# The ternary feed-forward stage on pairs of hidden tiles

## The chip, the cores and the metric

The program runs on one core of a Trainium2 chip. The metric is the device time of one execution in microseconds, less being better. The core has TensorE (matmuls into PSUM), VectorE, ScalarE, GpSimd and SyncE, which run their own instruction streams and meet at semaphores.

## The reference

The program is a small vision tower on 16 images of 256 rows of 256 values (4096 rows): a wavelet tokenizer, an attention layer, a mixture of experts, a recurrent time-mix layer, a channel-mix layer, and last a ternary feed-forward layer. The change touches only the last one. On rows x (after a layer norm) it computes:

```
def ternary_linear(x, w):
    alpha = mean(abs(w))
    w_t   = sign(w) * (abs(w) > 0.5 * alpha)          # -1, 0 or 1
    rms   = sqrt(sum(x * x, -1)) / sqrt(d)
    return (x / (rms + 1e-8)) @ w_t.T
h = h + ternary_linear(gelu(ternary_linear(layernorm(h), w_up)), w_down)   # w_up 1024 x 256, w_down 256 x 1024
```

The division by the rms of the 1024 hidden values is a scale per row, so the kernel applies it after the second product; it needs the sum of squares of the hidden values of each row.

## The kernel before

`ternary_stage` turns the two weights into ternary ones and then runs over NB = 8 blocks of 512 rows. Hidden units lie on partitions: a block has NH = 8 hidden tiles j of 128 units by 512 columns. Values that are multiplied on TensorE are split into a high part, rounded to the matmul's format, and a low part, the rest, and both are multiplied.

One block i is, for each hidden tile j:

- TensorE, `up(i, j)` (L2488): four matmuls of 512 columns into one of two PSUM tiles `p_u`. It waits for the Gelu that read that PSUM tile two tiles ago, and at j = 0 for both `x_lo` halves of the block.
- ScalarE, L2569: Gelu from PSUM into a ring of four `act_out` tiles; then, one tile behind, `high` (L2555) copies a tile to `hid_hi`.
- VectorE, L2644: the square of the tile into a ring of four `squares` tiles; then, one tile behind, `low` (L2624) subtracts `hid_hi` from the tile into `hid_lo`.
- GpSimd, L2600 and L2603: adds the squares up into one tile `squares_sum`; its first add of a block waits until TensorE's `sums` have read the block before.
- TensorE, `down(i, j - 3)` (L2499): eight matmuls of 256 columns into `p_y`, LAG = 3 tiles behind `up`, as soon as `hid_lo` is there.

Between these stand once a block: `transposes(i+1, kt)` on TensorE at j = 0 and 3 (the next block's normalized rows into `p_t`), `rows(i+1, kt)` on ScalarE at j = 1 and 4 (`p_t` to `x_hi`, L2549), `rows_low(i+1, kt)` on VectorE at j = 2 and 5 (L2620), the normalized rows `xn` of block i+2 on VectorE at j = 5 (L2616), `sums(i-1)` on TensorE at j = 4 (L2513: the column sums of `squares_sum` by matmuls against ones), `root_mean(i-1)` on ScalarE at j = 5 (L2561; root and Gelu lie in different function tables, so a table is loaded before it and another before the next Gelu), and `results(i-1)` on VectorE at j = 7 (L2628 to L2635: rms + eps, reciprocal, and h updated from `p_y`). SyncE stores a block of h when it is updated.

The order on each engine is written out by hand in its `body`; an engine takes its instructions in that order, and semaphores (`s_...`) are what it waits on.

Of the kernel before, what the change touches and what calls it, by code (L numbers as in the profile page):

```python
# [12 lines left out]
F32 = mybir.dt.float32  # L13
F32R = mybir.dt.float32r
ALU = mybir.AluOpType
ACT = mybir.ActivationFunctionType
AX = mybir.AxisListType

P = 128
B, S, D = 16, 256, 256  # L20
KT = D // P
NT = B * S // P
BT = 4
NB = NT // BT
BLK = BT * P
# [6 lines left out]
LAG = 2  # L32
# [2327 lines left out]
def ternary_stage(chip, a, out):  # L2360
# [4 lines left out]
    NH = 4 * D // P  # L2365
    LAG = 3
    RING = 4
    with ExitStack() as ctx:
        def sb(name, shape, dt=F32):
            return ctx.enter_context(nc.sbuf_tensor(name, shape, dt))  # L2370
# [4 lines left out]
        sem = stage_semaphores(nc, ctx)  # L2375
# [61 lines left out]
        xn = sb("xn3", [P, BT, D])  # L2437
        act_out = sb("act_out", [P, RING, BLK])
        squares = sb("squares", [P, RING, BLK])
        acc = sb("squares_sum", [P, BLK])  # L2440
# [14 lines left out]
        s_sq = sem("gelu_squared")  # L2455
# [4 lines left out]
        s_dn = [sem(f"down3_applied{j}") for j in range(NH)]  # L2460
# [4 lines left out]

        with nc.Block() as block:
# [8 lines left out]
            def _(pe):  # L2478
                def transposes(i, kt, first=False):
                    if kt == 0:  # L2480
                        pe.wait_ge(s_xn, BT * (i + 1))
                    if kt or not first:
                        pe.wait_ge(s_xl, KT * i + kt)
                    for t in range(BT):
                        mm = pe.transpose(p_t[:, t * P:(t + 1) * P], xn[:, t, kt * P:(kt + 1) * P], chip.ident[:, :])  # L2485
                    mm.then_inc(s_tr, 1)
# [12 lines left out]
                def down(i, j, parity):  # L2499
                    pe.wait_ge(s_hl, NH * i + j + 1)  # L2500
                    for t in range(BT):

                        y = p_y[parity][:, t]
                        pe.matmul(y, hid_hi[:, j, t * P:(t + 1) * P], w_down[:, j], start=(j == 0 and t % 2 == 0), stop=False, skip_group_check=True)  # L2504
                        mm = pe.matmul(y, hid_lo[:, j, t * P:(t + 1) * P], w_down[:, j], start=False, stop=(j == NH - 1), skip_group_check=True)  # L2505
                    mm.then_inc(s_dn[j], 1)

                def sums(i, first=False):
                    pe.wait_ge(s_ac, (NH - 1) * (i + 1))
                    if not first:  # L2510
                        pe.wait_ge(s_rt, i)
                    for t in range(BT):
                        mm = pe.matmul(p_s[:, t:t + 1], acc[:, t * P:(t + 1) * P], ones[:, 0:1], start=(t == 0), stop=(t == BT - 1), skip_group_check=True)  # L2513
                    mm.then_inc(s_ss, 1)

                def body(i, parity, first=False, second=False, last=False):
                    for j in range(NH):
                        up(i, j, first)
                        if j == LAG and not first and not second:
                            pe.wait_ge(s_h, BT * (i - 1))  # L2520
                        if j >= LAG:
                            down(i, j - LAG, parity)
                        elif not first:
                            down(i - 1, NH + j - LAG, 1 - parity)
                        if j == 0 and not last:
                            transposes(i + 1, 0)
                        if j == 3 and not last:
                            transposes(i + 1, 1)
                        if j == 4 and not first:
                            sums(i - 1, second)  # L2530

                for kt in range(KT):
                    transposes(0, kt, first=True)
# [7 lines left out]
                for j in range(NH - LAG, NH):  # L2541
                    down(NB - 1, j, 1)
                sums(NB - 1)

            @block.scalar
            def _(act):
# [4 lines left out]
                def high(i, j, first):  # L2551
                    act.wait_ge(s_ge, NH * i + j + 1)
                    if not first:
                        act.wait_ge(s_dn[j], i)
                    act.activation(hid_hi[:, j], act_out[:, j % RING], ACT.Copy).then_inc(s_hh, 1)  # L2555
# [7 lines left out]
                def body(i, first=False, second=False, last=False):  # L2563
                    for j in range(NH):
                        act.wait_ge(s_up, NH * i + j + 1)
                        if j >= RING or not first:
                            act.wait_ge(s_hl, NH * i + j - RING + 1)
                            act.wait_ge(s_sq, NH * i + j - RING + 1)
                        act.activation(act_out[:, j % RING], p_u[j % 2][:, :], ACT.Gelu).then_inc(s_ge, 1)  # L2569
                        if j:  # L2570
                            high(i, j - 1, first)
                        elif not first:
                            high(i - 1, NH - 1, second)
                        if j == 1 and not last:
                            rows(i + 1, 0)
                        if j == 4 and not last:
                            rows(i + 1, 1)
                        if j == 5 and not first:
                            root_mean(i - 1, second)
# [8 lines left out]
                high(NB - 1, NH - 1, False)  # L2588
                root_mean(NB - 1)

            @block.gpsimd
            def _(pool):
                def body(i, first=False):

                    for j in range(1, NH):
                        pool.wait_ge(s_sq, NH * i + j + 1)
                        if j == 1:
                            if not first:
                                pool.wait_ge(s_ss, i)
                            pool.tensor_tensor(acc[:, :], squares[:, 0], squares[:, 1], ALU.add).then_inc(s_ac, 1)  # L2600
                        else:
                            pool.wait_ge(s_ac, (NH - 1) * i + j - 1)
                            pool.tensor_tensor(acc[:, :], acc[:, :], squares[:, j % RING], ALU.add).then_inc(s_ac, 1)  # L2603

                body(0, first=True)
                with pool.Fori(1, NB, 1) as i:
                    body(i)

            @block.vector
            def _(dve):  # L2610
                def rows(i, first=False):
                    if not first:
                        dve.wait_ge(s_tr, KT * i)
                    for t in range(BT):
                        tile = ds(BT * i + t, 1)
                        dve.tensor_scalar(xn[:, t:t + 1], chip.h[:, tile], chip.mv[:, tile, 0], scale[:, tile], ALU.subtract, ALU.mult).then_inc(s_xn, 1)  # L2616
# [5 lines left out]
                def low(i, j):  # L2622
                    dve.wait_ge(s_hh, NH * i + j + 1)
                    dve.tensor_tensor(hid_lo[:, j], act_out[:, j % RING], hid_hi[:, j].bitcast(F32), ALU.subtract).then_inc(s_hl, 1)  # L2624

                def results(i, parity):
# [5 lines left out]
                    dve.wait_ge(s_dn[NH - 1], i + 1)  # L2632
# [4 lines left out]
                def body(i, parity, first=False, ahead=2):  # L2637
                    for j in range(NH):
                        dve.wait_ge(s_ge, NH * i + j + 1)
                        if j >= RING:  # L2640
                            dve.wait_ge(s_ac, (NH - 1) * i + max(j - RING, 1))
                        elif not first:
                            dve.wait_ge(s_ac, (NH - 1) * i + j - RING + 1)
                        dve.tensor_tensor(squares[:, j % RING], act_out[:, j % RING], act_out[:, j % RING], ALU.mult).then_inc(s_sq, 1)  # L2644
                        if j:
                            low(i, j - 1)
                        elif not first:
                            low(i - 1, NH - 1)
                        if j == 2 and ahead >= 1:
                            rows_low(i + 1, 0)  # L2650
                        if j == 5 and ahead >= 1:
                            rows_low(i + 1, 1)
                        if j == 5 and ahead >= 2:
                            rows(i + 2)
                        if j == 7 and not first:
                            results(i - 1, 1 - parity)

                rows(0, first=True)
                for kt in range(KT):
                    rows_low(0, kt)  # L2660
                rows(1)
                body(0, 0, first=True)
                with dve.Fori(0, NB // 2 - 2, 1) as n:
                    body(2 * n + 1, 1)
                    body(2 * n + 2, 0)
                body(NB - 3, 1)
                body(NB - 2, 0, ahead=1)
                body(NB - 1, 1, ahead=0)
                low(NB - 1, NH - 1)
# [104 lines left out]
```

## Time and profile before

| | us |
|---|---|
| median of 3 runs (2211.91 to 2213.23) | 2212.11 |
| the profiled execution | 2205.89 |
| its span, first to last instruction | 2204.1 |
| TensorE, VectorE, ScalarE, GpSimd busy in the span | 1624.6, 1593.7, 991.7, 575.1 |
| mean granted TensorE clock in the span (1 is 2.4 GHz) | 0.884 |

The profile shows one execution. Its times count from the start of the span. Busy time adds up the durations of an engine's instructions; TensorE's matmuls are pipelined, so the start-to-start time of two of them is a better price than the duration. `PEclk` is the clock that TensorE was granted in a stretch, as a share of 2.4 GHz; it has two levels, 1.00 and 0.50. A row of a timeline may merge several equal instructions (x4), and in square brackets it gives the idle time of the engine ahead of it and what ended it.

### The profile page before, as it was taken

The numbers are of one execution on the slowest core, as the hardware profiler recorded it, in microseconds if no ns is written. First come the engines' busy times: TensorE is split into PE (matmuls) and PEld (weight loads), VectorE is DVE, ScalarE is ACT, GpSimd is POOL, SyncE is SP. The second block draws the span as 40 slices with busy tenths as digits, with TensorE's granted clock in tenths as the row PEclk, the third lists the DMA queues.
The fourth block names the chain that finished last, engine by engine and source line by source line (L and its number), as shares of the span: only waits on it lengthen the run. The fifth ranks groups of instructions, "written<-read, shape, count | busy, mean of one in ns | idle before, by whom it ended". The sixth has DMA issues, their size and how long they took to land. (4 is left out here: it accounts for less than half of the span.)

```text
span 2204.1 us, 31009 instructions
## 1 busy us (share of the span) xinstructions
PE 1624.6 (74%) x9824; PEld 1399.2 (63%) x9824; DVE 1593.7 (72%) x3110; ACT 991.7 (45%) x1701; POOL 575.1 (26%) x427
## 2 busy tenths in 40 slices
PE   0036666362669986999999999919997499984876
PEld 0035555352558776999999999904554487773665
DVE  8957999753458774677777777747998477766787
ACT  0017676122234442444444444417885444543554
POOL 0204344202720001233333333210000133312553
PEclk9987777555789997999999999959998799996999
DMA  4230000012677878443635243330000100001001
GB/s 135 100 103 1 0 0 0 30 51 81 125 193 267 248 270 329 112 120 70 210 72 143 44 140 99 81 105 0 0 0 0 43 1 0 0 0 40 20 19 39
DMA packets 102256, 181.52 MB, mean 82 GB/s; under 512 B 27184, under 2 KB 81200, under 8 KB 97536
## 3 DMA queue, kind: packets, MB, share of 16 engines
q1 hardware_dynamic: 85120, 159.59, 22.0%
q0 software_dynamic: 17024, 20.53, 5.4%
q8 instruction: 59, 0.97, 0.2%
q14 instruction: 53, 0.43, 0.1%
HBM read 267.31 MB, written 70.14 MB: 153 GB/s over the span
## 5 line engine op out<-in xcount | busy, mean ns | idle before, releaser
L110 PE MATMUL p_r<-xs_hi,w_r 128*128 128x256 f32 x1248 | 355.6, 285 | 1.4 <-DVE xs_lo L1605 1.4
L112 PE MATMUL p_r<-xs_hi,w_r 128*128 128x256 f32 x1248 | 352.1, 282 | 0.0
L111 PE MATMUL p_r<-xs_lo,w_r 128*128 128x256 f32 x1248 | 352.0, 282 | 0.0
L110 PEld LDWEIGHTS p_r<-xs_hi,w_r 128*128 128x128 f32 x1248 | 236.1, 189 | 1.8 <-DVE xs_lo L1605 1.8
L111 PEld LDWEIGHTS p_r<-xs_lo,w_r 128*128 128x128 f32 x1248 | 236.2, 189 | 0.0
L112 PEld LDWEIGHTS p_r<-xs_hi,w_r 128*128 128x128 f32 x1248 | 236.0, 189 | 0.0
L1483 POOL DMA_INDIRECT h_acc<-y_out,slot_token x78 | 127.1, 1630 | 357.4 <-ACT y_out L1567 291.0
L1579 ACT ACTIVATE lin_r<-p_r,b 128x256 f32<-128x256 f32 x312 | 130.2, 468 | 149.7 <-issue 131.1
L1834 PE MATMUL p_j<-xa,wm_f 128*128 128x512 f32 (+1 forms) x384 | 170.1, 601 | 0.9 <-ACT gate L1918 0.9
L110 PE MATMUL p_s<-x_hi,w_hi_s 128*128 (+1 forms) x256 | 108.4, 423 | 71.1 <-PEq L1237 43.2
L1632 DVE SCALAR_TENSOR_TENSOR g_r<-p_r,b,lin_r 128x256 f32<-128x256 f32 x156 | 68.3, 480 | 107.9 <-ACT lin_r L1579 107.9
L1475 POOL DMA_INDIRECT x_in<-token_rows,slot_token x78 | 79.1, 1014 | 253.8 <-POOLq L1220 220.2
L2285 POOL TENSOR_TENSOR xk_lo<-mixed,xk_hi 128x512 f32 x16 | 22.3, 1415 | 428.5 <-ACT xk_hi L2234 428.5
L1834 PEld LDWEIGHTS p_j<-xa,wm_f 128*128 128x128 f32 x384 | 73.4, 193 | 89.2 <-issue 88.9
L111 PE MATMUL p_s<-x_lo,w_hi_s 128*128 (+1 forms) x256 | 106.4, 415 | 0.0
L112 PE MATMUL p_s<-x_hi,w_lo_s 128*128 (+1 forms) x256 | 106.2, 415 | 0.0
L110 PEld LDWEIGHTS p_s<-x_hi,w_hi_s 128*128 128x128 f32 x256 | 52.3, 204 | 84.8 <-issue 54.9
L1641 DVE SCALAR_TENSOR_TENSOR li_r<-p_r,b,lin_r 128x256 f32<-128x256 f32 x156 | 68.4, 480 | 49.9 <-ACT lin_r L1579 49.9
L1316 POOL DMA_INDIRECT slot_list<-choice_pair,choice_slot x64 | 69.4, 1085 | 132.6 <-POOLq L1237 113.4
L2334 DVE TENSOR_TENSOR sqr<-pos 128x512 f32<-128x512 f32 x64 | 55.8, 872 | 59.6 <-ACT pos L2255 59.1
L2504 PE MATMUL p_y<-w_down,hid_hi 128*128 128x256 f32 x256 | 67.2, 295 | 34.7 <-DVE hid_lo L2624 34.4
L1362 DVE TENSOR_TENSOR chunk<-chunk 128x1280 fp32r<-128x1280 f32 x32 | 47.6, 1488 | 60.0 <-ACT chunk L1338 60.0
(392 smaller groups left out, 5083.6 us busy)
## 6 DMA issues: line engine op xcount, KB each, us to landing
w_r<-w_split SPq DMA_DIRECT2D x78, 2048.0 KB
w_r<-w_split SPq DMA_DIRECT2D x39, 1024.0 KB
w_split<-chunk SPq DMA_DIRECT2D x32, 1024.0 KB, 6.0
chunk<-in_w SPq DMA_DIRECT2D x32, 512.0 KB, 3.8
w_split<-chunk SPq DMA_DIRECT2D x32, 256.0 KB, 6.3
b<-in_b_out SPq DMA_DIRECT2D x39, 128.0 KB, 2.0
h<-in_x SPq DMA_DIRECT2D x4, 1024.0 KB, 5.9
h_rows<-h SPq DMA_DIRECT2D x4, 1024.0 KB, 3.9
```

Of the source, the lines that this page charges most:

```text
L110: pe.matmul(out, w_hi, m_hi, start=(first and k == 0), stop=False)
L111: pe.matmul(out, w_hi, m_lo, start=False, stop=False)
L112: mm = pe.matmul(out, w_lo, m_hi, start=False, stop=(last and k == n - 1))
L1316: pool.indirect_dma_start(scratch["slots"], bass.IndirectOffsetOnAxis(ap=route.slot[:, c, t:t + 1], axis=0), route.pair[:, c, t], None).th ...
L1475: pool.indirect_dma_start(x_in[:, n % RING, t], None, scratch["xn"], bass.IndirectOffsetOnAxis(ap=route.token[:, RT * listed(n) + t, 0:1], ...
L1483: pool.indirect_dma_start(scratch["h_acc"], bass.IndirectOffsetOnAxis(ap=route.token[:, RT * listed(n) + t, 0:1], axis=0), y_out[:, n % RI ...
L1579: act.activation(lin[:, hf, c], p1[hf][:, c], ACT.Identity, bias=b13[:, parity, 4 * (2 * t + c) + 2 * hf:4 * (2 * t + c) + 2 * hf + 1]).th ...
L1632: dve.scalar_tensor_tensor(out=g[:, c], in0=p3[0][:, c], scalar=bias(t, c, 1), in1=lin[:, 0, c], op0=ALU.add, op1=ALU.mult).then_inc(s_st, 1)
L1641: dve.scalar_tensor_tensor(out=li[:, c], in0=p3[1][:, c], scalar=bias(t, c, 3), in1=lin[:, 1, c], op0=ALU.add, op1=ALU.mult).then_inc(s_st, 1)
L1834: mm = pe.matmul(p_j[n % 4][:, :], w_f[:, k, shifted, v, m * P:(m + 1) * P], ring_block(x_ring, k, i, 1 - shifted), start=(k == 0 and shif ...
L2334: dve.tensor_tensor(sqr[:, j % 2], pos[:, j % 2], pos[:, j % 2], ALU.mult).then_inc(s_sq, 1)
L2504: pe.matmul(y, hid_hi[:, j, t * P:(t + 1) * P], w_down[:, j], start=(j == 0 and t % 2 == 0), stop=False, skip_group_check=True)
```

## The change

The loop goes over NPR = 4 pairs q of hidden tiles instead of 8 tiles. Gelu and `up` stay at single tiles of 512 columns; `high`, `low`, the squares and the adds go over a pair, 1024 columns, in one instruction. The squares of pairs 0, 2 and 3 are made on ScalarE (`Square`), that of pair 1 on VectorE; the adds move from GpSimd to VectorE (`add_squares`), and GpSimd has no work left in this stage. The sum of squares has two halves of 512 columns, which `sums` adds up with twice the matmuls, and two copies by the block's parity; `xn` has two copies as well, and `act_out` and `squares` hold all four pairs. `down` goes over a pair and trails by LAG = 2 pairs. The steps that stand once a block are placed anew: TensorE has transposes at pairs 0 and 2 and `sums` at pair 1; ScalarE has `rows` at pairs 1 and 3 and `root_mean` at pair 2; VectorE has `xn` at pair 0, `rows_low` at pairs 1 and 3 and `results` at pair 3. Of the lines taken out only a few are shown, as they stand in the listing above:

```diff
@@ -2363,8 +2363,7 @@
-    LAG = 3
-    RING = 4
+    LAG = 2
...
+        NPR = NH // 2
+        xn = sb("xn3", [P, 2, BT, D])
+        act_out = sb("act_out", [P, NPR, 2, BLK])
+        squares = sb("squares", [P, NPR, 2, BLK])
+        acc = sb("squares_sum", [P, 2, 2, BLK])
...
+                def down(i, q, parity):
+                    pe.wait_ge(s_hl, NPR * i + q + 1)
+                    for j in (2 * q, 2 * q + 1):
+                        for t in range(BT):
+                            y = p_y[parity][:, t]
+                            pe.matmul(y, hid_hi[:, j, t * P:(t + 1) * P], w_down[:, j], start=(j == 0 and t % 2 == 0), stop=False, skip_group_check=True)
+                            mm = pe.matmul(y, hid_lo[:, j, t * P:(t + 1) * P], w_down[:, j], start=False, stop=(j == NH - 1), skip_group_check=True)
+                    mm.then_inc(s_dn[q], 1)
+                def sums(i, parity, first=False):
+                    pe.wait_ge(s_ac, (NPR - 1) * (i + 1))
                     if not first:
                         pe.wait_ge(s_rt, i)
                     for t in range(BT):
...
+                        for half in range(2):
+                            mm = pe.matmul(p_s[:, t:t + 1], acc[:, parity, half, t * P:(t + 1) * P], ones[:, 0:1], start=(t == 0 and half == 0),
+                                           stop=(t == BT - 1 and half == 1), skip_group_check=True)
                     mm.then_inc(s_ss, 1)
 
                 def body(i, parity, first=False, second=False, last=False):
...
+                    for q in range(NPR):
+                        up(i, 2 * q, first)
+                        up(i, 2 * q + 1, first)
+                        if q == LAG and not first and not second:
                             pe.wait_ge(s_h, BT * (i - 1))
...
+                        if q >= LAG:
+                            down(i, q - LAG, parity)
                         elif not first:
...
+                            down(i - 1, NPR + q - LAG, 1 - parity)
+                        if q == 0 and not last:
+                            transposes(i + 1, 1 - parity, 0)
+                        if q == 2 and not last:
+                            transposes(i + 1, 1 - parity, 1)
+                        if q == 1 and not first:
+                            sums(i - 1, 1 - parity, second)
 
...
+                def gelus(i, q, first):
+                    if not first:
+                        act.wait_ge(s_hl, NPR * (i - 1) + q + 1)
+                    if q == 1 and not first:
+                        act.wait_ge(s_sqd, i)
+                    for j in range(2):
+                        act.wait_ge(s_up, NH * i + 2 * q + j + 1)
+                        act.activation(act_out[:, q, j], p_u[j][:, :], ACT.Gelu).then_inc(s_ge, 1)
+                def high(i, q, first):
+                    act.wait_ge(s_ge, NH * i + 2 * q + 2)
+                    if not first:
+                        act.wait_ge(s_dn[q], i)
+                    act.activation(hid_hi[:, 2 * q:2 * q + 2], act_out[:, q], ACT.Copy).then_inc(s_hh, 1)
+                def square(i, q, first):
+                    if not first:
+                        act.wait_ge(s_ac, (NPR - 1) * (i - 1) + max(q, 1))
+                    act.activation(squares[:, q], act_out[:, q], ACT.Square).then_inc(s_sqa, 1)
 
...
+                    for q in range(NPR):
+                        gelus(i, q, first)
+                        high(i, q, first)
+                        if q != 1:
+                            square(i, q, first)
+                        if q == 1 and not last:
                             rows(i + 1, 0)
...
+                        if q == 2 and not first:
+                            root_mean(i - 1, second)
+                        if q == 3 and not last:
                             rows(i + 1, 1)
...
 
...
-            @block.gpsimd
-            def _(pool):
...
+                def low(i, q):
+                    dve.wait_ge(s_hh, NPR * i + q + 1)
+                    dve.tensor_tensor(hid_lo[:, 2 * q:2 * q + 2], act_out[:, q], hid_hi[:, 2 * q:2 * q + 2].bitcast(F32), ALU.subtract).then_inc(s_hl, 1)
+                def square(i):
+                    dve.wait_ge(s_ge, NH * i + 4)
+                    if not isinstance(i, int) or i:
+                        dve.wait_ge(s_ac, (NPR - 1) * i)
+                    dve.tensor_tensor(squares[:, 1], act_out[:, 1], act_out[:, 1], ALU.mult).then_inc(s_sqd, 1)
+                def add_squares(i, q, parity, early=False):
+                    if q == 1:
+                        if not early:
+                            dve.wait_ge(s_ss, i - 1)
+                        dve.wait_ge(s_sqa, (NPR - 1) * i + 1)
+                        dve.wait_ge(s_sqd, i + 1)
+                        dve.tensor_tensor(acc[:, parity], squares[:, 0], squares[:, 1], ALU.add).then_inc(s_ac, 1)
+                    else:
+                        dve.wait_ge(s_sqa, (NPR - 1) * i + q)
+                        dve.wait_ge(s_ac, (NPR - 1) * i + q - 1)
+                        dve.tensor_tensor(acc[:, parity], acc[:, parity], squares[:, q], ALU.add).then_inc(s_ac, 1)
 
...
+                def body(i, parity, first=False, early=False, ahead=2):
+                    for q in range(NPR):
+                        low(i, q)
+                        if q == 0 and ahead >= 2:
+                            rows(i + 2, parity)
+                        if q == 1:
+                            square(i)
+                        if q:
+                            add_squares(i, q, parity, early)
+                        if q == 1 and ahead >= 1:
                             rows_low(i + 1, 0)
...
+                        if q == 3 and ahead >= 1:
                             rows_low(i + 1, 1)
...
+                        if q == 3 and not first:
                             results(i - 1, 1 - parity)
 
...
```

## Rows read from the trace of the kernel before

**Rows 1.** Windows: stretch, length, busy of PE, PEld, DVE, ACT, POOL, PEclk, DMA share.

```profile
2013.70:2031.38 17.68, 16.02 (x80) 13.65 (x81) 13.22 (x21) 9.34 (x18) 8.35 (x5) 0.84 0.00 1
2031.38:2167.03 135.65, 109.44 (x675) 92.12 (x673) 111.70 (x162) 75.84 (x127) 72.82 (x43) 0.99 0.06 20
2167.03:2204.09 37.06, 21.84 (x138) 18.58 (x136) 26.28 (x38) 14.02 (x23) 13.37 (x9) 0.90 0.13 43
```

**Rows 2.** Waits from 2015 to the end: total us, times, longest.

```profile
POOL squares_sum L2600 <- PE p_s L2513: 57.1, 7, 9.2
...
PE p_y L2504 <- DVE hid_lo L2624: 34.4, 26, 2.5
...
DVE squares L2644 <- POOL squares_sum L2600: 25.3, 7, 3.7
```

**Rows 3.** Timeline of GpSimd and VectorE: start, duration, instruction.

```profile
2090.93 6.86 POOL L2603 TENSOR_TENSOR squares_sum<-squares_sum,squares 128x512 f32<-128x512 f32 x4
...
2093.20 1.77 DVE L2644 TENSOR_TENSOR squares<-act_out 128x512 f32<-128x512 f32 x1
...
2105.64 0.69 DVE L2644 TENSOR_TENSOR squares<-act_out 128x512 f32<-128x512 f32 x1
```

**Rows 4.** Groups of 1024 columns: count, busy us, mean ns, idle before.

```profile
L1903 ACT ACTIVATE keep_add<-part 128x1024 f32<-128x1024 f32 x16 | 16.7, 1042 | 0.0
...
L1263 DVE TENSOR_TENSOR w_lo_s<-raw_s,w_hi_s 128x1024 fp32r<-128x1024 f32 x5 | 6.1, 1226 | 26.4 <-ACT w_hi_s L1257 26.4
```

**Rows 5.** Timeline of ScalarE in blocks 1 and 4.

```profile
2037.57 0.60 ACT L2569 ACTIVATE act_out<-p_u 128x512 f32<-128x512 f32 x1 [0.29 <-PE p_u L2496]
...
2038.06 0.62 ACT L2555 ACTIVATE hid_hi<-act_out 128x512 fp32r<-128x512 f32 x1
...
2114.33 1.28 ACT L2561 ACT_TABLE_LOAD   x1
...
2117.11 0.60 ACT L2569 ACTIVATE act_out<-p_u 128x512 f32<-128x512 f32 x1
```

**Rows 6.** Timeline of TensorE in blocks 1 and 7.

```profile
2036.42 0.40 PE L2495 MATMUL p_u<-xt_hi,w_up 128*128 128x512 f32 x1
...
2037.37 0.28 PE L2504 MATMUL p_y<-w_down,hid_hi 128*128 128x256 f32 x1
...
2040.64 0.66 PE L2485 MATMUL p_t<-ident,xn 128*128 128x128 f32 x4 [0.28 <-DVE xt_lo L2620]
...
2042.08 0.28 PE L2504 MATMUL p_y<-w_down,hid_hi 128*128 128x256 f32 x1
...
2043.03 0.95 PE L2513 MATMUL p_s<-ones,squares_sum 128*128 128x1 f32 x8
...
2044.85 0.28 PE L2504 MATMUL p_y<-w_down,hid_hi 128*128 128x256 f32 x1
...
2184.68 0.39 PE L2504 MATMUL p_y<-w_down,hid_hi 128*128 128x256 f32 x1 [2.16 <-DVE hid_lo L2624]
```

**Rows 7.** Windows around waits of TensorE, columns as in the first group.

```profile
657.40:661.20 3.80, 0.03 (x1) 0.00 (x0) 3.80 (x10) 0.60 (x2) 0.00 (x0) 0.93 0.61 151
...
661.20:664.10 2.90, 2.86 (x13) 2.89 (x14) 2.19 (x4) 1.85 (x3) 0.00 (x0) 0.50 0.93 364
...
792.40:797.20 4.80, 4.76 (x17) 4.38 (x18) 3.99 (x7) 2.37 (x3) 0.00 (x0) 0.50 0.88 336
...
2162.60:2165.90 3.30, 3.30 (x12) 3.01 (x13) 3.30 (x4) 1.02 (x2) 2.58 (x2) 0.50 0.00 0
...
2184.00:2186.00 2.00, 1.32 (x10) 1.27 (x11) 2.00 (x2) 1.69 (x3) 1.68 (x2) 1.00 0.03 8
```

**Rows 8.** Timeline of VectorE at the end of the stage.

```profile
2197.85 0.17 DVE L2628 TENSOR_SCALAR rms<-rms 128x4 f32<-128x4 f32 x1 [2.69 <-ACT rms L2561]
...
2198.27 1.66 DVE L2635 SCALAR_TENSOR_TENSOR h<-p_y,rms,h 128x256 f32<-128x256 f32 x4
```

**Rows 9.** Group of the squares on ScalarE in the attention stage.

```profile
L616 ACT ACTIVATE sq<-p_j,b_f 128x512 f32<-128x512 f32 x48 | 33.1, 690 | 48.5 <-PE p_j L112 46.5
```

More of the change, by code:

```diff
@@ L2435, in _ @@
                     n += 3
[L2437 to L2440, printed above, removed]
+        NPR = NH // 2
[3 more added lines that the diff above has]
+        acc = sb("squares_sum", [P, 2, 2, BLK])
         hid_hi = sb("hid3_hi", [P, NH, BLK], F32R)
@@ L2454, in ternary_stage @@
         s_ge = sem("gelu_ready")
-        s_sq = sem("gelu_squared")
+        s_sqa = sem("gelu_squared_on_act")
+        s_sqd = sem("gelu_squared_on_dve")
         s_ac = sem("squares_added")
@@ L2459, in ternary_stage @@
         s_ss = sem("squares_summed")
-        s_dn = [sem(f"down3_applied{j}") for j in range(NH)]
+        s_dn = [sem(f"down3_applied{q}") for q in range(NPR)]
         s_rt = sem("rms_ready")
@@ L2478, in _, with transposes @@
             def _(pe):
-                def transposes(i, kt, first=False):
+                def transposes(i, parity, kt, first=False):
                     if kt == 0:
@@ L2484, in transposes @@
                     for t in range(BT):
-                        mm = pe.transpose(p_t[:, t * P:(t + 1) * P], xn[:, t, kt * P:(kt + 1) * P], chip.ident[:, :])
+                        mm = pe.transpose(p_t[:, t * P:(t + 1) * P], xn[:, parity, t, kt * P:(kt + 1) * P], chip.ident[:, :])
                     mm.then_inc(s_tr, 1)
@@ L2497, in up @@
                     mm.then_inc(s_up, 1)
[L2499 to L2509, printed above, removed]
+                def down(i, q, parity):
[8 more added lines that the diff above has]
+                    pe.wait_ge(s_ac, (NPR - 1) * (i + 1))
                     if not first:
@@ L2512, in sums @@
                     for t in range(BT):
-                        mm = pe.matmul(p_s[:, t:t + 1], acc[:, t * P:(t + 1) * P], ones[:, 0:1], start=(t == 0), stop=(t == BT - 1), skip_group_check=True)
+                        for half in range(2):
+                            mm = pe.matmul(p_s[:, t:t + 1], acc[:, parity, half, t * P:(t + 1) * P], ones[:, 0:1], start=(t == 0 and half == 0),
+                                           stop=(t == BT - 1 and half == 1), skip_group_check=True)
                     mm.then_inc(s_ss, 1)
                 def body(i, parity, first=False, second=False, last=False):
-                    for j in range(NH):
-                        up(i, j, first)
-                        if j == LAG and not first and not second:
+                    for q in range(NPR):
+                        up(i, 2 * q, first)
+                        up(i, 2 * q + 1, first)
+                        if q == LAG and not first and not second:
                             pe.wait_ge(s_h, BT * (i - 1))
-                        if j >= LAG:
-                            down(i, j - LAG, parity)
+                        if q >= LAG:
+                            down(i, q - LAG, parity)
                         elif not first:
[L2524 to L2530, printed above, removed]
+                            down(i - 1, NPR + q - LAG, 1 - parity)
[5 more added lines that the diff above has]
+                            sums(i - 1, 1 - parity, second)
                 for kt in range(KT):
-                    transposes(0, kt, first=True)
+                    transposes(0, 0, kt, first=True)
                 body(0, 0, first=True)
@@ L2540, in _ @@
                 body(NB - 1, 1, last=True)
-                for j in range(NH - LAG, NH):
-                    down(NB - 1, j, 1)
-                sums(NB - 1)
+                for q in range(NPR - LAG, NPR):
+                    down(NB - 1, q, 1)
+                sums(NB - 1, 1)
             @block.scalar
@@ L2549, in rows @@
                     act.activation(ring_block(x_hi, kt, i), by_image(p_t[:, :]), ACT.Copy).then_inc(s_xh, 1)
-                def high(i, j, first):
-                    act.wait_ge(s_ge, NH * i + j + 1)
+                def gelus(i, q, first):
                     if not first:
-                        act.wait_ge(s_dn[j], i)
-                    act.activation(hid_hi[:, j], act_out[:, j % RING], ACT.Copy).then_inc(s_hh, 1)
+                        act.wait_ge(s_hl, NPR * (i - 1) + q + 1)
[13 more added lines that the diff above has]
+                    act.activation(squares[:, q], act_out[:, q], ACT.Square).then_inc(s_sqa, 1)
                 def root_mean(i, first=False):
@@ L2563, in body @@
                 def body(i, first=False, second=False, last=False):
[L2564 to L2574, printed above, removed]
+                    for q in range(NPR):
[4 more added lines that the diff above has]
+                        if q == 1 and not last:
                             rows(i + 1, 0)
-                        if j == 4 and not last:
+                        if q == 2 and not first:
+                            root_mean(i - 1, second)
+                        if q == 3 and not last:
                             rows(i + 1, 1)
-                        if j == 5 and not first:
-                            root_mean(i - 1, second)
                 for kt in range(KT):
@@ L2587, in _, with rows @@
                 body(NB - 1, last=True)
-                high(NB - 1, NH - 1, False)
                 root_mean(NB - 1)
-            @block.gpsimd
-            def _(pool):
[L2593 to L2607, printed above, removed]
             @block.vector
             def _(dve):
-                def rows(i, first=False):
-                    if not first:
-                        dve.wait_ge(s_tr, KT * i)
+                def rows(i, parity, early=False):
+                    if not early:
+                        dve.wait_ge(s_tr, KT * (i - 1))
                     for t in range(BT):
                         tile = ds(BT * i + t, 1)
-                        dve.tensor_scalar(xn[:, t:t + 1], chip.h[:, tile], chip.mv[:, tile, 0], scale[:, tile], ALU.subtract, ALU.mult).then_inc(s_xn, 1)
+                        dve.tensor_scalar(xn[:, parity, t:t + 1], chip.h[:, tile], chip.mv[:, tile, 0], scale[:, tile], ALU.subtract, ALU.mult).then_inc(s_xn, 1)
                 def rows_low(i, kt):
@@ L2620, in rows_low @@
                     dve.tensor_tensor(ring_block(x_lo, kt, i), by_image(p_t[:, :]), ring_block(x_hi, kt, i).bitcast(F32), ALU.subtract).then_inc(s_xl, 1)
-                def low(i, j):
-                    dve.wait_ge(s_hh, NH * i + j + 1)
-                    dve.tensor_tensor(hid_lo[:, j], act_out[:, j % RING], hid_hi[:, j].bitcast(F32), ALU.subtract).then_inc(s_hl, 1)
+                def low(i, q):
[8 more added lines that the diff above has]
+                    if q == 1:
+                        if not early:
+                            dve.wait_ge(s_ss, i - 1)
[6 more added lines that the diff above has]
+                        dve.tensor_tensor(acc[:, parity], acc[:, parity], squares[:, q], ALU.add).then_inc(s_ac, 1)
                 def results(i, parity):
@@ L2631, in results @@
                     dve.wait_ge(s_rc, 2 * i + 2)
-                    dve.wait_ge(s_dn[NH - 1], i + 1)
+                    dve.wait_ge(s_dn[NPR - 1], i + 1)
                     for t in range(BT):
@@ L2635, in results @@
                         dve.scalar_tensor_tensor(out=h, in0=p_y[parity][:, t:t + 1], scalar=rms[:, t:t + 1], in1=h, op0=ALU.mult, op1=ALU.add).then_inc(s_h, 1)
[L2637 to L2649, printed above, removed]
+                def body(i, parity, first=False, early=False, ahead=2):
[8 more added lines that the diff above has]
+                        if q == 1 and ahead >= 1:
@@ L2650, in body @@
                             rows_low(i + 1, 0)
-                        if j == 5 and ahead >= 1:
+                        if q == 3 and ahead >= 1:
                             rows_low(i + 1, 1)
-                        if j == 5 and ahead >= 2:
-                            rows(i + 2)
-                        if j == 7 and not first:
+                        if q == 3 and not first:
                             results(i - 1, 1 - parity)
-                rows(0, first=True)
+                rows(0, 0, early=True)
@@ L2659, in _ @@
                 for kt in range(KT):
                     rows_low(0, kt)
-                rows(1)
-                body(0, 0, first=True)
-                with dve.Fori(0, NB // 2 - 2, 1) as n:
+                rows(1, 1, early=True)
+                body(0, 0, first=True, early=True)
+                body(1, 1, early=True)
+                with dve.Fori(1, NB // 2 - 1, 1) as n:
+                    body(2 * n, 0)
                     body(2 * n + 1, 1)
-                    body(2 * n + 2, 0)
@@ L2666, in _ @@
-                body(NB - 3, 1)
                 body(NB - 2, 0, ahead=1)
                 body(NB - 1, 1, ahead=0)
-                low(NB - 1, NH - 1)
                 results(NB - 1, 1)
```

## The prediction

> **What bounds the kernel now.** I began with the windows of the last stage and its waits, then read its timeline engine by engine. The stage's eight blocks are 190.4 us of a span of 2204.1: 17.68 for block 0, 135.65 for blocks 1 to 6 (22.6 each), 37.06 from the start of block 7 to the end [rows 1]. No engine fills them: TensorE is busy 109.4 of the 135.65, VectorE 111.7, ScalarE 75.8, and the clock is granted at 0.99. The order of waits says why [rows 2]: GpSimd waits 57.1 us for TensorE's `sums` matmuls before it may overwrite the one `squares_sum`; VectorE waits 25.3 us for GpSimd's first add; TensorE waits 34.4 us for `hid_lo`. So block i+1 cannot go on squaring until block i has been summed, and the low halves behind that square come late. Beside GpSimd's run of adds from 2090.93, a VectorE operation of 512 columns takes 1.77 us; at 2105.64, with GpSimd idle until 2112, the same one takes 0.69 [rows 3]. That loop is the bound, not throughput.
>
> **What goes.** GpSimd's 56 adds, the wait for `squares_sum` (two copies now) and the operations of 1.77 us. VectorE per block becomes 4 `low`, 1 square and 3 adds of 1024 columns at 1.23 each [rows 4], hence 1.13 from start to start if 0.1 of each overlaps its successor, 9.0 us; with 2 `rows_low` (0.69, as any other of 512 columns), 4 `rows` and `results` about 14 us. It stops being a limit. ScalarE gains 3 squares: 8 Gelus at 0.49, 7 operations of 1024 columns at 0.93 (1.04 long [rows 4], 0.11 overlapped, as a Gelu of 0.60 lets the next begin after 0.49 [rows 5]), two `xt_hi` and the two table loads, 14 to 15 us.
>
> **TensorE per block.** One `up` takes 0.95, one `down` 0.95, a set of four transposes 0.49 more than the `up` behind it, the eight `sums` matmuls 0.87 more than theirs [rows 6]. `sums` now covers two halves, sixteen matmuls, 1.74. In all 15.2 + 0.98 + 1.74 = 17.9 us. If that were the bound, a block would lose 4.7 us.
>
> **What is late next.** It is not, because a step moved. `up(i+1,0)` needs the second `rows_low(i+1,1)`. Before, ScalarE copies `xt_hi` at j = 4 and VectorE subtracts at j = 5, three tiles ahead of need. Now the transposes stand at the end of pair 2, ScalarE's copy at the end of pair 3, behind `high` and `square` of that pair, and VectorE's subtraction behind `low` and `add_squares` of pair 3. All of it starts only when the last Gelu is done. From the start of `up(i,0)`, at full clock:
> - TensorE reaches the end of up5 after six `up`, four `down`, one set of transposes and `sums`: 5.70 + 3.80 + 0.49 + 1.74 = 11.73. Gelu 5 starts 0.20 behind the last matmul's successor [rows 5, 6]: 11.93.
> - ScalarE: high 2 at 12.42, square 2 at 13.35, done 14.39; load of the root's table, root, load of Gelu's table, 2.78 [rows 5]: Gelu 6 at 17.17, long after up6 was ready. Gelu 7 17.66, high 3 18.15, square 3 19.08, `xt_hi` 20.01 to 20.6.
> - VectorE: low 3 at 19.19, add 3 at 20.32, `rows_low` 21.45 to 22.14. With 0.1 for two hand-overs between engines (an estimate) the next block starts at 22.2 to 22.3; I take 22.3.
>
> TensorE has by then been idle since 17.9, in one wait of 4.4 us per block. The other new waits cost nothing: `down` trails by two pairs and its low half is some 7 us early; the transposes of pair 2 need `rows_low(i+1,0)` at 13.6 and it is done at 12.2; `sums` reads a copy finished a block before; `results` stands behind `rows_low(i+1,1)` and TensorE asks for it 10 us later. Behind the waiting `xt_hi` copy on ScalarE stands only Gelu 0 of the next block, which needs that block anyway. SyncE's stores follow `results` as before.
>
> **The clock.** Before, TensorE's waits in blocks 1 to 6 are spread out. In the shared expert's stage the engine idled for 3.8 us from 657.4 and came back at 0.50, the lower level (1.2 GHz), for 2.9 us of work; behind another wait, up to 792.4, it worked 4.8 us at 0.50; and in blocks 1 to 6 here, 3.3 us from 2162.6 [rows 7]. One wait of 2.16 us, up to 2184.68, did not cost the clock: it stands at 1.00 in the window around its end [rows 6, 7]. The new wait of 4.4 us is longer than both waits whose length is given. Work in a low stretch takes twice as long, so a fall costs half of it: 1.45, 2.40, or 1.65 from the stretch of this very stage, which I take. It falls on up0 to up3, at the head of the chain above, so it is paid in full. (The Trainium skill, TensorE: Matmul & The Clock Gate, section HAM oscillation — how this bites in real kernels, tells of a kernel whose bursts are parted by a wait in each iteration and which pays the fall in each; by that rule every block pays, as I assume, and by the bare chain none would. The rows agree for waits of this length.)
>
> **First and last block.** Block 0 has no `down` behind its first four tiles and begins at the low clock as before (0.84 in the mean over the block [rows 1]); with two `up`, the transposes and most of the third `up` at about twice their time (1.9, 1.7, 0.7 and 1.5, an estimate from [rows 6]), up5 ends 8.7 after its start, down(0,0) 10.6; but `rows_low(1,0)` now stands behind low 1, the square and add 1, and the transposes come at 12.8; up6 and up7 end at 15.2, and the chain of pair 3 (`high`, `square`, `xt_hi`, add, `rows_low`) ends at 20.0, against 17.68: +2.3. Block 7 has no transposes: Gelu 6 at 16.7, low 3 18.8, add 3 19.9, `results(6)` to 23.2. The root's table load waited for the last `h` before and does so again, so the root is taken at 24.5, and `rms` and `h`, 2.08 from the first to the end of the last, and 4.16 from there to the end of the span [rows 8] give 31.0, against 37.06: -6.1. Before, this tail had the slow operations and single-tile steps.
>
> **Sum.** 6 x (22.3 - 22.6) = -1.9; +2.3; -6.1: -5.6 us at full clock. Seven waits between blocks, seven falls at 1.65: +11.6. Together +6.0 on the profiled execution (2205.89, span 2204.09), so 2211.9; the median of the runs is 6.2 above that execution, and the same change on 2212.11 gives 2218.1.
>
> **Rivals.**
> 1. The clock holds in the waits (the faster side). Place: the first `up` pairs of each block; price: all 11.6 back, -5.6, 2206.5. It decides if fewer than three to four of seven waits end at 0.50 (5.6 / 1.65 = 3.4). For it: the 2.16 us wait that held; against it: the new wait is twice that and the one of 3.8 us fell.
> 2. The falls come, but half of each low stretch passes while TensorE still waits: in the wait of 3.8 us the mean clock is 0.93, so it fell before the wait was over [rows 7]. Price 0.8 each, 5.8 in all: +0.2, 2212.3. Against it: 2.9 us of work at 0.50 were left even so.
> 3. Each fall is as long as the longest: 7 x 2.40 = 16.8, +11.2, 2223.3.
> 4. Square is no member of Gelu's table. ScalarE would load tables around it; the loads ahead of square 2 and square 3 lie on the chain, about 1.3 each, 2.6 a block, some 20 us: 2238. Against it: 48 squares in the attention stage stand with no table load on their line, where the loads for root and Gelu are rows of their own [rows 5, 9]. (The Trainium skill, ScalarE: Activation LUTs, section Table sets: the hidden batching unit, lists relu, copy, identity and abs as present in every set and does not name Square there; by the letter of that list this rival would hold, and the trace of before, where Square ran among functions other than Gelu, cannot refute it.)
> 5. The change does not free VectorE: operations stay at 1.77. Against it: 0.69 with GpSimd idle [rows 3]. It would add 2 us to the chain; I give it no chance of its own.
>
> **How the numbers follow.** Forecast 0.52 with its own range of 2214 to 2223; rival 1 0.13; rival 2 and chains shorter than mine by 0.5 us a block 0.18; rival 3 0.13; rival 4 0.04. About 0.2% (4.4 us) is what a measurement of this kernel tells from no change: under 2207.7 is faster, over 2216.5 slower. The forecast lies 1.6 us above that line and gives a third of its chance below it. Slower: 0.35 + 0.13 + 0.04 and a rest, 0.55; same 0.30; faster 0.15. The range runs from the clock that holds (2206.5) to the longest falls with 0.4 us a block of error in the chain (2226).
>
> **What would show it.** Right: no GpSimd and no 1.77 us operation in the stage; block starts 23.5 to 24.5 apart; TensorE's longest wait at line `up`, for `rows_low`, 4 to 5 us in each block; PEclk 0.50 right behind it; add 3 between square 3 and `rows_low`; two table loads a block. Wrong: block starts near 22.3 with the clock at 1.00 (rival 1); a third table load (rival 4); a wait at `down` or before `sums` (the chain is another); or `rows_low` ahead of add 3.

## The result, and the profile after

The change makes the kernel slower: 2220.6 us (2215.4 to 2224.3, 10 runs) against 2210.3 (2207.4 to 2213.2, 10 runs), a ratio of 1.0045 with a 95% interval of 1.0034 to 1.0056, which is 7.5 to 12.4 us. 2218.1 was forecast.

The two profiled spans, 2204.1 and 2222.5, differ by more than the stage does. In the profile after, block 0 starts 10.5 us later (2024.23 against 2013.70), and nothing ahead of it was changed; over all the profiles of this study that start lies anywhere from 2013.7 to 2027.9. So everything below is read from the stage alone, from the first `up` of block 0 to the end of the span: 190.4 us before, 198.3 after, +7.9 (forecast: +6.0).

The windows of the stage after, split at the starts of blocks 0, 1 and 7 (columns as in [rows 1]):

```profile
2024.23:2044.61 20.38, 15.43 (x73) 12.61 (x73) 13.17 (x18) 13.01 (x18) 0.00 (x0) 0.87 0.00 1
2044.61:2189.70 145.09, 117.46 (x721) 105.65 (x721) 80.51 (x111) 92.75 (x120) 0.00 (x0) 0.92 0.06 19
2189.70:2222.50 32.80, 24.46 (x160) 22.32 (x160) 15.31 (x26) 15.96 (x20) 0.00 (x0) 0.87 0.14 48
```

Against [rows 1]: block 0 takes 20.4 instead of 17.7, blocks 1 to 6 take 145.1 instead of 135.7, 24.2 each in the mean, and the tail 32.8 instead of 37.1. VectorE is busy 80.5 us in the middle row, not 111.7, GpSimd not at all; TensorE's clock is 0.92, not 0.99. The waits of blocks 1 to 6 and of the start of block 7, as in [rows 2] with total, count and longest:

```profile
DVE hid_lo L2616 <- ACT hid_hi L2566: 63.1, 24, 3.9
ACT act_out L2560 <- PE p_u L2494: 51.2, 36, 3.8
PE p_u L2493 <- DVE xt_lo L2612: 30.5, 7, 4.6
```

All three waits of [rows 2] are gone from these blocks. VectorE waits for ScalarE, ScalarE for TensorE, and TensorE for one thing only: `xt_lo` at the first `up` of a block, seven times, 4.6 us at the longest. The end of one block and the start of the next, ScalarE, VectorE and TensorE in turn (timeline: start, duration, instruction):

```profile
2104.85 0.60 ACT L2560 ACTIVATE act_out<-p_u 128x512 f32<-128x512 f32 x1 [0.34 <-PE p_u L2494]
2105.48 1.06 ACT L2566 ACTIVATE hid_hi<-act_out 128x1024 fp32r<-128x1024 f32 x1
2106.45 1.04 ACT L2571 ACTIVATE squares<-act_out 128x1024 f32<-128x1024 f32 x1
2107.51 1.28 ACT L2577 ACT_TABLE_LOAD   x1
...
2110.28 1.09 ACT L2560 ACTIVATE act_out<-p_u 128x512 f32<-128x512 f32 x2
2111.40 1.06 ACT L2566 ACTIVATE hid_hi<-act_out 128x1024 fp32r<-128x1024 f32 x1
2112.36 1.04 ACT L2571 ACTIVATE squares<-act_out 128x1024 f32<-128x1024 f32 x1
2113.31 0.58 ACT L2551 ACTIVATE xt_hi<-p_t 128x512 f32 x1
```

```profile
2112.49 1.23 DVE L2616 TENSOR_TENSOR hid_lo<-act_out,hid_hi 128x1024 fp32r<-128x1024 f32 x1 [3.56 <-ACT hid_hi L2566]
2113.63 1.22 DVE L2634 TENSOR_TENSOR squares_sum<-squares_sum,squares 128x1024 f32<-128x1024 f32 x1
2114.77 0.68 DVE L2612 TENSOR_TENSOR xt_lo<-p_t,xt_hi 128x512 fp32r<-128x512 f32 x1
```

```profile
2110.68 0.28 PE L2504 MATMUL p_y<-w_down,hid_lo 128*128 128x256 f32 x1
2115.58 0.79 PE L2493 MATMUL p_u<-xt_hi,w_up 128*128 128x512 f32 x1 [4.62 <-DVE xt_lo L2612]
2116.17 0.63 PE L2494 MATMUL p_u<-xt_lo,w_up 128*128 128x512 f32 x1
```

Read them downward: Gelu 5 at 2104.85, `high` and `square` of pair 2, the two table loads with the root between, Gelus 6 and 7, `high`, `square` and at last `xt_hi`; on VectorE `low`, the add and only then `xt_lo`, which ends at 2115.45; TensorE, idle since 2110.96, starts 0.13 later. Its first matmul takes 0.79 and the next 0.63, where one of 512 columns took 0.40 in [rows 6]. The windows around that wait show the clock:

```profile
2106.00:2110.90 4.90, 4.90 (x35) 4.38 (x33) 2.36 (x2) 4.84 (x7) 0.00 (x0) 1.00 0.00 0
2110.90:2115.60 4.70, 0.08 (x2) 0.02 (x1) 3.08 (x5) 2.96 (x4) 0.00 (x0) 0.94 0.00 0
2115.60:2118.50 2.90, 2.90 (x7) 2.32 (x8) 1.80 (x5) 0.60 (x1) 0.00 (x0) 0.51 0.00 0
2118.50:2121.00 2.50, 2.50 (x22) 2.41 (x21) 0.23 (x1) 1.92 (x3) 0.00 (x0) 1.00 0.62 210
```

1.00 before the wait, 0.51 for the 2.9 us of work behind it, then 1.00 again: the same picture as [rows 7] had in another stage.

The blocks are not alike. They start at 2024.23, 2044.61, 2067.28, 2091.51, 2115.58, 2139.59, 2164.95 and 2189.70, so blocks 1 to 6 take 22.7, 24.2, 24.1, 24.0, 25.4 and 24.8. The windows of block 1 and of the work behind the waits that blocks 5 and 6 start with:

```profile
2044.61:2067.28 22.67, 18.05 (x120) 16.40 (x121) 12.12 (x16) 15.46 (x20) 0.00 (x0) 1.00 0.00 1
2139.59:2145.70 6.11, 6.11 (x20) 5.34 (x21) 2.40 (x6) 2.87 (x4) 0.00 (x0) 0.50 0.26 86
2164.95:2169.60 4.65, 4.65 (x14) 3.88 (x15) 1.85 (x6) 1.40 (x3) 0.00 (x0) 0.50 0.31 105
```

Block 1 has no fall of the clock at all; in blocks 5 and 6 TensorE works 6.1 and 4.7 us at the lower level, not 2.9.

### The profile page after: what moved, and what is told of

Same layout as the page of the kernel before. It is cut to its first block and busy times, and to the rows that moved or that the text cites. A ratio compares the mean times of both kernels' runs of the same rounds, so it can differ in the third digit from the quotient of the medians.

```text
span 2222.5 us, 30799 instructions
## 1 busy us (share of the span) xinstructions
PE 1632.3 (73%) x9888; PEld 1412.8 (64%) x9888; DVE 1551.7 (70%) x3046; ACT 1014.0 (46%) x1693; POOL 478.0 (22%) x371
## 5 line engine op out<-in xcount | busy, mean ns | idle before, releaser
L2616 DVE TENSOR_TENSOR hid_lo<-act_out,hid_hi 128x1024 fp32r<-128x1024 f32 x32 | 39.2, 1225 | 81.6 <-ACT hid_hi L2566 81.6
```

## The experiments

Two theories were to be told apart. Mine: the block is set by one wait, at the first `up` of a block (up0), on the late `rows_low(i+1,1)`, and each such wait also costs a stretch at the lower clock. Against it: the wait only shows a bound that lies elsewhere (ScalarE with its table loads, TensorE's larger `sums`, VectorE's adds), or the clock is a side effect. Ratios are to the kernel before, run on the same chip with each group; "block" is the mean of blocks 1 to 6 from each profile, "stage" as above, from the one profiled execution of each kernel. The changed kernel was measured in another group than e1 to e4, so what they give over it is read from the stage; the ratios put it higher (15 us for e2, 8 for e3, 6 for e4).

| run | ratio (95%) | block | stage |
|---|---|---|---|
| before | 1 | 22.6 | 190.4 |
| after | 1.0045 (1.0034 to 1.0056) | 24.2 | 198.3 |
| e1, rows early | 0.9848 (0.9836 to 0.9861) | 18.5 | 159.8 |
| e2, busy in the wait | 0.9977 (0.9968 to 0.9986) | 22.7 | 187.9 |
| e3, half of sums | 1.0007 (0.9997 to 1.0017) | 23.4 | 193.3 |
| e4, low before add 3 | 1.0016 (1.0005 to 1.0027) | 23.5 | 194.2 |
| e5, before with two sums | 0.9920 (0.9905 to 0.9934) | 20.3 | 175.7 |
| e8, before with late rows | 1.0111 (1.0095 to 1.0126) | 26.1 | 215.8 |
| e6, root in pair 1 | 0.9834 (0.9820 to 0.9847) | 18.4 | 156.2 |
| e7, folded sums | 0.9814 (0.9800 to 0.9827) | 17.6 | 150.5 |
| e9, low before add 2 | 0.9798 (0.9783 to 0.9813) | 17.0 | 146.5 |

**The step put back where it was early.** On the changed kernel, for ScalarE and VectorE:

```diff
-                        if q == 2 and not first:
-                            root_mean(i - 1, second)
-                        if q == 3 and not last:
+                        if q == 2 and not last:
                             rows(i + 1, 1)
+                        if q == 2 and not first:
+                            root_mean(i - 1, second)
...
-                        if q == 3 and ahead >= 1:
+                        if q == 2 and ahead >= 1:
                             rows_low(i + 1, 1)
```

> ScalarE's second copy of the next block's rows moves from the end of pair 3 to pair 2, ahead of root_mean, and VectorE's rows_low(i+1,1) from behind add 3 to behind add 2; nothing else. Theory (one wait at up0 on that step, and the clock fall behind it, cost the block): xt_hi at 14.3, rows_low done by 16.5, so up0 of the next block waits only for Gelu 6, done at 18.3; block 18.4 instead of 24.2, clock 1.00 throughout, the stage 35 to 40 us shorter: about 2182, ratio to before 0.987. Rival A (ScalarE's chain with two table loads is the bound wherever the rows stand): block stays over 22, time over 2210. Rival B (another wait takes its place, at down or before the transposes): block about 21, some 2198.

2181.5 us against 2214.8 for the kernel before on that chip. Nothing but two places changed, and the block fell from 24.2 to 18.5; ScalarE still does the same work and both table loads, which rules rival A out. The window of blocks 1 to 6 and, from its waits, the largest left on TensorE's `up` (PEld is its weight load):

```profile
2038.31:2149.58 111.27, 108.34 (x722) 98.36 (x721) 79.62 (x110) 90.15 (x119) 0.00 (x0) 1.00 0.07 24
```

```profile
PE p_u L2493 <- ACT act_out L2560: 2.9, 6, 0.5
PEld p_u L2493 <- ACT act_out L2560: 2.7, 4, 0.7
```

The clock is 1.00, TensorE is busy 108.3 of 111.3 us, and up0 now waits at most 0.5 us, for Gelu 6, as expected.

**The wait kept, TensorE kept busy in it.** On TensorE, at the end of a block:

```diff
+                        if q == 3 and not last:
+                            if not first:
+                                pe.wait_ge(s_rt, i)
+                            for _ in range(28):
+                                pe.matmul(p_s[:, 2 * P:4 * P], w_up[:, 0, 0:P], w_down[:, 0], start=True, stop=True, skip_group_check=True)
```

> 28 extra matmuls of 256 columns on TensorE at the end of each block but the last, into unused columns of the PSUM bank of p_s; their results are read by nobody. They fill some 3.3 of the 4.6 us that TensorE waits at up0; the chain through ScalarE and VectorE is untouched. Theory: the clock stays at 1.00, block 22.3 to 22.7 instead of 24.2, about 10 us off: 2210 to 2211. Rival (the falls cost nothing, or fall on work beside the chain): time stays at 2220, or gets worse by what the extra matmuls add.

TensorE's timeline at the end of a block:

```profile
2103.68 3.51 PE L2537 MATMUL p_s<-w_down,w_up 128*128 128x256 f32 x28
2108.47 0.50 PE L2493 MATMUL p_u<-xt_hi,w_up 128*128 128x512 f32 x1 [1.28 <-DVE xt_lo L2617]
```

The 28 useless matmuls take 3.5 us, 1.28 of waiting are left, and the first `up` starts at full speed. The window of blocks 1 to 6 has the clock at 1.00:

```profile
2040.41:2176.47 136.06, 128.56 (x891) 118.50 (x889) 80.47 (x111) 92.78 (x120) 0.00 (x0) 1.00 0.06 20
```

Every block takes 22.6 to 22.7, the stage 10.4 less than after. The work was added, none removed: so the lower clock behind the waits costs 10.4 us of the stage, and without it the change would be 2.5 us ahead of the kernel before by the profiles, and 5 by the runs (ratio 0.9977).

**Two terms of the chain.** `sums` over one half (e3: the loop over `half` goes and only `acc[:, parity, 0, ...]` is read, so the kernel leaves out half of the sum of squares), and on VectorE `rows_low(i + 1, 1)` ahead of `add_squares` at q == 3 (e4).

> sums reads only the first half of squares_sum, eight matmuls as before the change instead of sixteen; half of the sum of squares is left out. Theory: sums lies between up0 and up5, on the chain, so each block is shorter by 0.87: block 23.3, seven times 0.87 = 6 us, about 2214.5; the wait at up0 stays 4.6. Rival (TensorE's work is hidden by the wait, so its amount does not matter): 2220, the wait grows by 0.9.

> On VectorE rows_low(i+1,1) stands ahead of add_squares of pair 3 instead of behind it. Theory: it then starts when xt_hi ends, 0.84 earlier than now; block 23.4, the wait at up0 3.8 and still followed by the lower clock; seven times 0.84 = 6 us, about 2214.5. Rival (VectorE's add is beside the path; ScalarE's copy ends last anyway): 2220.

TensorE's wait for `xt_lo` in each, total, count and longest:

```profile
PE p_u L2493 <- DVE xt_lo L2610: 30.6, 7, 4.7
```

```profile
PE p_u L2493 <- DVE xt_lo L2612: 24.7, 7, 3.8
```

Removing TensorE's work between up0 and up5 left the wait as long as it was and shortened the block by 0.8, the stage by 5.0: that work is on the chain even though TensorE idles 4.6 us a block. Removing the add from ahead of `xt_lo` shortened the wait by 0.8 and the block by 0.7, the stage by 4.1; the falls remained. They were not equally long in the three kernels (the clock of blocks 1 to 6 is 0.92 after, 0.88 in e3, 0.90 in e4), so block 1, in which TensorE works at full speed in all three, is the fairest: 21.84 in e3 and 21.85 in e4 against 22.67, that is 0.83 and 0.82, where 0.87 and 0.84 were expected. Both rivals are out.

**The parts of the change alone, on the kernel before.** Two copies of `squares_sum` with `if not early: pool.wait_ge(s_ss, i - 1)` in GpSimd's loop (e5); and `rows(i + 1, 1)` and `rows_low(i + 1, 1)` both moved to j == 7 (e8).

> The kernel before with one part of the change alone: two copies of squares_sum, so GpSimd's first add of a block no longer waits for the sums matmuls of the block before. GpSimd's adds, single tiles and the places of all steps stay. Theory (that wait held the loop, as the prediction said): GpSimd's wait for sums and VectorE's wait behind it are gone, block 19 to 21 instead of 22.7, ratio to before 0.990 to 0.994. Rival (the adds beside VectorE are what costs, and the wait only shows it): block 22 to 22.7, ratio 0.998 to 1.000.

> The kernel before with another part of the change alone: ScalarE's rows(i+1,1) at the end of j = 7 instead of j = 4, and VectorE's rows_low(i+1,1) at j = 7 instead of j = 5, as late as the change has them. Theory (this placement is what cost the change its gain): up0 of the next block waits 2 to 3 us for rows_low, block 24.5 to 25.5, ratio to before 1.005 to 1.009. Rival (late rows are harmful only with operations over pairs; here GpSimd's loop ends last anyway): block 22.7, ratio 1.000.

In e5 GpSimd no longer waits for `sums`; the largest waits left on GpSimd and on TensorE's matmuls are

```profile
POOL squares_sum L2603 <- DVE squares L2646: 31.8, 32, 2.4
...
PE p_y L2504 <- DVE hid_lo L2626: 17.5, 15, 2.3
```

The block fell to 20.3 with all of GpSimd's adds in place: the single copy was what held it at 22.6. In e8 the late rows cost the old loop 3.5 us a block, more than I had given; TensorE's wait is

```profile
PE p_u L2495 <- DVE xt_lo L2620: 26.7, 7, 4.1
```

and I had left out that these waits, too, end at the lower clock: 0.88 in the mean of its blocks 1 to 6. So, on the kernel before, one part of the change alone gains 0.8% and another alone loses 1.1%. What the pairs give by themselves was not run.

**A faster kernel.** Three steps on top of e1, each aimed at what ended TensorE's last wait. e6: `sums` at pair 0, `root_mean` at pair 1, `rows_low(i + 1, 0)` directly behind `low(i, 1)`. e7: one more VectorE operation, and eight `sums` matmuls:

```diff
+                def fold(i, parity):
+                    dve.wait_ge(s_ac, (NPR - 1) * (i + 1))
+                    dve.tensor_tensor(total[:, parity], acc[:, parity, 0], acc[:, parity, 1], ALU.add).then_inc(s_fo, 1)
```

e9: `rows_low(i + 1, 1)` ahead of `add_squares` at q == 2.

> On top of rows placed early: sums(i-1) on TensorE at pair 0 and root_mean(i-1) on ScalarE at pair 1, behind the first copy of rows, and rows_low(i+1,0) on VectorE directly behind low 1. Theory: with rows early, up0 waits only for Gelu 6, which stands behind the two table loads; placed in pair 1, where ScalarE makes no square, they end before Gelu 4 is late, and the block falls to TensorE's own 17.9 from 18.5: 4 us less than rows placed early alone, ratio to before about 0.983. Rival (Gelu 4 and 5, now behind the loads, are late in their turn): block 18.5 or more, ratio 0.985 or above.

> On top of that: VectorE adds the two halves of squares_sum into one tile of 512 columns (one more operation of 0.69 a block), and sums is eight matmuls again. Theory (TensorE is then the bound): 0.87 less a block, 17.1, about 6 us, ratio 0.980. Rival (VectorE's added operation or another engine's wait takes it back): block 17.9, ratio 0.983.

> On top of the folded sums: VectorE's rows_low(i+1,1) ahead of the add of pair 2 instead of behind it. Theory (the 0.4 us that TensorE still waits at up0 in each block are that one add, since Gelu 6 is no longer late): block 17.1 to 17.2 instead of 17.55, 3 us less, ratio to before 0.980. Rival (TensorE itself takes 17.5 and the wait would only move): block 17.5, ratio 0.9814.

e6 gave the ratio but not the block: 18.4, not 17.9. Most of its 3.6 us came from block 0 (15.9 instead of 17.2) and the tail (29.6 instead of 31.2). VectorE's timeline tells why:

```profile
2096.12 1.22 DVE L2616 TENSOR_TENSOR hid_lo<-act_out,hid_hi 128x1024 fp32r<-128x1024 f32 x1 [1.17 <-ACT hid_hi L2566]
2097.26 1.22 DVE L2634 TENSOR_TENSOR squares_sum<-squares_sum,squares 128x1024 f32<-128x1024 f32 x1
2098.40 0.68 DVE L2612 TENSOR_TENSOR xt_lo<-p_t,xt_hi 128x512 fp32r<-128x512 f32 x1
```

`xt_lo` stood behind an add again, now that of pair 2, and ended at 2099.08, just ahead of the next block's first `up` at 2099.21. e7 took 0.9 off the block by the shorter `sums` (17.55, not the 17.1 expected, since the wait stayed), and e9, which moved that one operation, another 0.6, to 16.95, a little below the 17.1 that I had summed for TensorE. e9 took 2169.3 us against 2214.2: 2.0% less than before. In its blocks 1 to 6 TensorE is busy without a gap and the clock is at 1.00, so TensorE is the bound:

```profile
2036.88:2138.57 101.69, 101.69 (x675) 92.79 (x673) 84.55 (x117) 89.43 (x120) 0.00 (x0) 1.00 0.08 27
```

## Why the prediction was right

- What bound the kernel before: right; e5 took that one wait away and gained 0.8%.
- VectorE and ScalarE stop being limits: right. Operations of 1024 columns take 1.22 on VectorE and 1.04 to 1.06 on ScalarE, as summed; no operation of 1.77 is left; the squares load no table (two loads a block, the rival of 20 us is out).
- What is late next: right in every step, which the rows of ScalarE and VectorE above show one by one. The size was 0.4 short: 22.7 at full clock (e2) instead of 22.3. From Gelu 5 to up0 it is 10.73 in the rows instead of 10.37. Most of the difference is the step from a Gelu to the `high` that waits for it: 0.63 (2104.85 to 2105.48), and it is paid at pairs 2 and 3. The prediction took 0.49 from [rows 5], but the `high` there copies the tile before and does not wait for the Gelu just ahead of it; here it does, and begins 0.03 after that Gelu's end.
- The clock: right in kind. Seven falls at 1.65 were 11.6; there were six, since the shorter wait at the end of block 0 (2.88 us) ended at 1.00 and block 1 took 22.7. That wait was short by the prediction's own numbers: up7 ends at 15.2, two `down` of 0.95 follow, and the chain ends at 20.0, which leaves 2.9, not 4.4. The six cost 10.4 by e2, 1.7 each in the mean; block by block against e2 it is 1.3 to 1.5 in four of them, and 2.7 and 2.1 in blocks 5 and 6. For the same reason the block starts lay 23.5 to 24.5 apart only in three of six blocks.
- First and last block: 20.0 forecast, 20.4 measured; the tail 31.0 at full clock, 31.3 in e2, 32.8 with its fall.
- The sum at full clock was the step that was off: -5.6 forecast, -2.5 measured by the profiles (e2 against before), 0.4 a block in six blocks and 0.3 to 0.6 at either end. The falls were 1.2 less than forecast, so the two errors partly cancel, and +7.9 came out instead of +6.0. The runs' interval of 7.5 to 12.4 us holds the first and not the second. By the runs e2 is 5 us ahead, close to the -5.6, and the falls would be 15; so that the block is 0.4 longer than summed is shown six times over, and how the rest splits between the two terms stays open.
- That 2218.1 lies so near 2220.6 is in part luck: the kernel before came out at 2210.3 over ten runs, 1.8 under the 2212.1 that the forecast was added to.
- Rivals: the clock that holds would have been e2 less its small extras, 0.23% faster than before; behind each of the six waits of 4.6 us the clock fell instead. The falls did not hide in the wait (rival 2): 2.9 us of work ran at 0.51 in the rows above. Falls of 2.4 each (rival 3) came near in two blocks of six. A table load more (rival 4) and operations that stay at 1.77 (rival 5) are out by the second point.

## What to carry to other kernels

When a loop is rewritten with larger tiles, list for every step that hands over to the next iteration which instruction comes last ahead of it, on each engine: an engine may be idle a fifth of the time and its own work still sit on the path. Put the work that the next iteration starts with ahead of the work that nobody waits for; here that was two places in two lists and worth 38.5 us of stage (e1). Price a long wait of TensorE at more than its length: behind the six waits of 4.6 us the matmuls ran at half speed for 2.9 to 6.1 us each.

## What the runs showed of the hardware

The granted clock does not follow the length of a wait alone. A wait of 2.88 us after block 0 ended at 1.00, though one of 2.15 us in the kernel before and one of 2.92 us in e8 ended at 0.50 (the matmul of the first; the window behind the second):

```profile
2162.59 0.58 PE L2504 MATMUL p_y<-w_down,hid_hi 128*128 128x256 f32 x1 [2.15 <-DVE hid_lo L2624]
```

```profile
2172.43:2175.25 2.82, 2.82 (x9) 2.43 (x10) 2.34 (x6) 0.57 (x2) 1.75 (x2) 0.50 0.00 0
```

Behind the waits of 4.6 us it was at 0.50 or fell within half a microsecond of the restart, each time. With 1.2 to 1.3 us of idle time left in the wait (e2) it stayed at 1.00 throughout blocks 1 to 6. And a ScalarE copy begins 0.63 us after the start of a Gelu of 0.60 us that it waits for, and 0.49 us after one that it only follows.
